# Graph attention layer on Trainium2: 32-column pick matrices, keys repeated by DMA, queries stored split

## The chip, the cores and the metric

One NeuronCore of a Trainium2 chip. The metric is the device time of one execution in microseconds (us). Engines: PE (TensorE), DVE (VectorE), ACT (ScalarE), POOL (GpSimd), SP (SyncE, which here only issues DMAs).

## The reference, cut to what matters

Inputs: x of 6250 x 512 (f32), and 106,250 edges `src`, `dst`, sorted by `dst` (17 edges to a node on average).

```
q, k, v = (h @ Wq), (h @ Wk), (h @ Wv)             # each as (n, 8 heads, 64)
e    = einsum('ehd,ehd->eh', k[src], q[dst]) / 8
m    = segment_max(e, dst)
ex   = exp(e - m[dst]);  z = segment_sum(ex, dst)
a    = segment_sum((ex / z[dst]) * v[src], dst)    # (n, 512)
x1   = layernorm(h + a @ Wo) * ln1_g + ln1_b
y    = layernorm(x1 + relu(x1 @ W1 + b1) @ W2 + b2) * ln2_g + ln2_b
out  = layernorm(x + y)
```

## The kernel before

The program runs in stages with a barrier between them. (1) The edge lists are read, and each block of 128 edges (a tile, 840 of them) gets its runs: stretches of edges with the same `dst`. A run's key is its number in the tile plus 16 times the tile's place in its group. (2) The projection stage: 49 tiles of 128 nodes. PE turns x and makes q, k and v from high and rest parts (36 matmuls a tile, L381), ACT evacuates them (`evacuate`, L401), SP stores them to `q_rows` and `kv_rows` (`store`, L325). Beside it DVE counts tiles and runs for each node, a chain of dependent instructions, and for each node tile POOL fetches a row of starts (`fetch`, L523). For the first 18 tiles DVE has two further instructions (`hit`, `run_dst`). (3) The edge stage, on which the change bears. (4) A stage that carries sums over tile borders, and (5) the output stage over 49 node tiles.

The edge stage goes by groups of 8 tiles (1024 edges), 105 groups, with three buffers (slots) for nearly everything. A general version stands in the same file for inputs where a tile has 16 runs or more; it isn't taken here. In the step for group c each engine follows an order written out by hand:

- POOL gathers for group c+1 the query rows of the group's 128 possible runs (`gather_queries`, L931) and eight times 128 rows of k and v, 4 KB each (`gather`, L940), and multiplies v by its weights for tiles 1, 3 and 5 of group c-1 (`weigh`, L948).
- PE spreads the keys over all partitions by a matmul with ones ("k", L1053); "x" expands the run's queries to the edges: the 0/1 matrix `expand` times the high and the rest part of q, two matmuls of 512 columns into one of two banks (L1064, L1066); "T" and "B" turn the scores and the peaks (L1074, L1082); "s" and "e" are the sums over the edges of a run, an f32 matmul of `pick` with the weighed v (L1093) and a small one for z and m (L1095), for group c-1 and group c-2. `pick` has 128 columns for each tile, so a tile's matmul writes all 128 rows of the bank.
- DVE multiplies k by the expanded q ("p", L1129), reduces over a head ("r", L1141), does the two scans for the maximum ("scans", L1150, L1155), subtracts ("subtract", L1166, L1168), makes the pick matrices ("picks", L1175), weighs tile 7 (L1183), and takes the rest part of the next queries ("split", L1134).
- ACT makes `expand` from the spread keys in two instructions for each half (L982, L986), copies the high part of the queries (L993), does the exponential (L1024), weighs tiles 0, 2, 4 and 6 in eight activations each (L1003), and evicts the sums (L1011, L1013).
- SP loads keys and breaks and stores the sums.

The two orders that matter most, on PE and on DVE (x3 is the expansion of tile 3 of the group c; e3 the sums of tile 3 of group c-2, s0 the sums of tile 0 of group c-1):

```
PE:  x0 x1 T e3 x2 B x3 k0 e4 x4 e5 k1 x5 e6 x6 e7 x7 s0 s1 s2
DVE: p0 copy p1 scans r0 p2 r1 subtract p3 r2 p4 r3 picks p5 r4 p6 r5 weigh p7 r6 split r7
```

x(n) waits for product n-2, which frees its bank; p(n) waits for x(n).

## Time and profile before

| | |
|---|---|
| median of 3 runs | 2914.06 us (2911.03 to 2916.51) |
| span of the profiled execution | 2900.8 us |
| busy PE / DVE / POOL / ACT | 2475.7 (85%) / 2474.3 (85%) / 1951.6 (67%) / 1535.6 us (53%) |
| edge stage | about 494 to 2250 us |
| DMA | 623 MB, mean 215 GB/s |

The profile is of one execution. A row of a list of groups names line, engine, operation, output<-inputs, shapes and count, then busy us, the mean ns of one, and the idle time of the engine ahead of them with what ended it ("issue": nothing that the profile shows). PE is a matmul, PEld a weight load; f32 matmuls stand as two. A row of a timeline gives start and length in us, engine, line and operation, xcount of merged instructions, and in brackets the idle time ahead of it and its releaser. A row of a table of windows gives the stretch, its length, the busy us (x instructions) of PE, PEld, DVE, ACT and POOL, the granted share of TensorE's clock (1.00 is 2.4 GHz, 0.50 is 1.2 GHz), the DMA engines' busy share, and GB/s.

### The profile page before, as it was taken

Reading aid. Unit: us, or ns where it says so; the run is one execution under the profiler, and the core shown is the slowest. Engines: PE = TensorE matmul, PEld = TensorE weight load, DVE = VectorE, ACT = ScalarE, POOL = GpSimd, SP = SyncE. Lnnn points to the kernel's source line nnn. Section 1 sums busy time; section 2 is a strip of 40 time slices with the busy share of each in tenths; the row PEclk is TensorE's granted clock in tenths of the full one; section 3 lists DMA queues with packets and bytes.
Section 4 is the critical chain, followed back from the end, with each engine's and each line's share of the span. In section 5 each row is a group of like instructions: output and inputs, shape, how many; then the busy total and the mean of one; then the engine's idle time right before and its main releaser. Section 6 shows DMA issues by size and latency. Waiting matters only on the chain. (4 is left out here: it accounts for less than half of the span.)

```text
span 2900.8 us, 44997 instructions
## 1 busy us (share of the span) xinstructions
PE 2475.7 (85%) x9333; PEld 1524.7 (53%) x9333; DVE 2474.3 (85%) x4881; ACT 1535.6 (53%) x4794; POOL 1951.6 (67%) x2132
## 2 busy tenths in 40 slices
PE   4999997888988899898898898898999557877776
PEld 2888885444555555555555555555555334444443
DVE  7997775898998898899999998988988469898987
ACT  1222222666766677667667676676677013333333
POOL 2111112887888888888888888888886058888886
PEclk9999998899999999999999999999999579999998
DMA  5333333888888888888888888888886243333332
GB/s 144 126 135 125 132 129 133 296 281 272 283 279 277 279 277 282 277 283 280 282 276 283 283 283 280 276 287 283 285 270 215 75 114 124 128 110 128 114 124 81
DMA packets 221821, 623.12 MB, mean 215 GB/s; under 512 B 31048, under 2 KB 47605, under 8 KB 221693
## 3 DMA queue, kind: packets, MB, share of 16 engines
q0 software_dynamic: 138768, 484.59, 50.3%
q1 hardware_dynamic: 82925, 137.36, 13.9%
q14 instruction: 113, 0.93, 0.1%
q8 instruction: 15, 0.25, 0.0%
HBM read 549.16 MB, written 85.79 MB: 219 GB/s over the span
## 5 line engine op out<-in xcount | busy, mean ns | idle before, releaser
L940 POOL DMA_INDIRECT kv<-kv_rows,idx x840 | 945.0, 1125 | 218.3 <-issue 200.6
L1093 PE MATMUL bank<-wv,pick 128*128 128x512 f32 x1680 | 936.0, 643 | 2.6 <-POOL wv L948 2.6
L1003 ACT ACTIVATE wv<-kv,zm 128x64 f32<-128x64 f32 x3360 | 833.7, 336 | 10.9
L1129 DVE TENSOR_TENSOR prod<-kv,bank 128x512 f32<-128x512 f32 x840 | 570.2, 679 | 137.2 <-PE bank L1066 89.6
L1141 DVE TENSOR_REDUCE score<-prod 128x8 f32<-128x512 f32 x840 | 565.4, 673 | 22.8 <-issue 22.8
L1095 PEld LDWEIGHTS bank<-zm,pick 128*128 128x128 f32 x1680 | 334.9, 199 | 435.4 <-issue 435.4
L1064 PE MATMUL bank<-q_g,expand 128*128 128x512 f32 x840 | 420.6, 501 | 80.5 <-DVE q_g L1134 56.2
L982 ACT ACTIVATE away<-bank,minus_p 128x512 bf16<-128x512 f32 x210 | 142.8, 680 | 500.2 <-PE bank L1053 500.2
L948 POOL TENSOR_TENSOR wv<-kv,zm 128x512 f32<-128x512 f32 x315 | 338.5, 1075 | 18.7 <-ACT zm L1024 10.9
L1066 PE MATMUL bank<-q_g,expand 128*128 128x512 f32 x840 | 348.1, 414 | 0.0
L1093 PEld LDWEIGHTS bank<-wv,pick 128*128 128x128 f32 x1680 | 299.9, 199 | 83.6 <-issue 27.4
L526 POOL DMA_INDIRECT row_of<-starts_rows,tile_i x49 | 49.0, 1001 | 395.0 <-DVE tile_f L455 395.0
L1095 PE MATMUL bank<-zm,pick 128*128 128x16 f32 x1680 | 252.4, 226 | 0.0
L1064 PEld LDWEIGHTS bank<-q_g,expand 128*128 128x128 f32 x840 | 167.4, 199 | 133.1 <-issue 92.7
L1561 PE MATMUL bank<-wo_sb,aT 128*128 128x512 f32 x392 | 179.0, 600 | 2.6 <-ACT aT L1580 2.6
L1066 PEld LDWEIGHTS bank<-q_g,expand 128*128 128x128 f32 x840 | 169.9, 202 | 4.9
L931 POOL DMA_INDIRECT q_f<-q_rows,q_idx x105 | 108.1, 1029 | 86.0 <-POOL idx L928 81.9
L1568 PE MATMUL bank<-w_sb,hT 128*128 128x512 f32 x196 | 98.0, 623 | 61.1 <-ACT hT L1617 61.1
L986 ACT ACTIVATE expand<-away 128x512 fp32r<-128x512 bf16 x210 | 132.6, 631 | 22.5
L1175 DVE TENSOR_TENSOR pick<-iota_row,runs_g 128x1024 f32<-128x1024 f32 x105 | 143.8, 1370 | 0.0
L1134 DVE TENSOR_TENSOR q_g<-q_f,q_g 128x512 fp32r<-128x512 f32 x105 | 129.0, 1229 | 16.9 <-ACT q_g L993 16.9
L1183 DVE TENSOR_TENSOR wv<-kv,zm 128x512 f32<-128x512 f32 x105 | 132.7, 1263 | 3.0 <-PE bank L1093 2.8
(222 smaller groups left out, 3800.4 us busy)
## 6 DMA issues: line engine op xcount, KB each, us to landing
parts<-part_sb SPq DMA_DIRECT2D x105, 264.0 KB, 5.4
kv_rows<-kv_out SPq DMA_DIRECT2D x49, 512.0 KB, 2.9
kv<-kv_rows,idx POOLq DMA_INDIRECT x840, 5.7
xt<-in_x_dram SPq DMA_DIRECT2D x49, 256.0 KB, 3.2
q_rows<-q_out SPq DMA_DIRECT2D x49, 256.0 KB, 2.0
x_one<-in_x_dram SPq DMA_DIRECT2D x49, 256.0 KB, 2.8
x_two<-in_x_dram SPq DMA_DIRECT2D x49, 256.0 KB, 3.8
out_dram<-o_sb SPq DMA_DIRECT2D x49, 256.0 KB, 2.1
```

The lines of the kernel that those rows point to most:

```text
L940: g.indirect_dma_start(out=kv[a.slot][:, j, :], out_offset=None, in_=kv_rows[:, :], in_offset=bass.IndirectOffsetOnAxis(ap=idx[a.slot][:, ...
L948: g.tensor_tensor(out=heads(wv[j][:, :]), in0=heads(kv[b.slot][:, j, DM:2 * DM]), in1=zm[b.slot][:, j, 0:H].unsqueeze(2).to_broadcast([P, ...
L982: act.activation(away[h][:, :], KEY[:, :], ACT.Abs, bias=minus_p[:, 0:1]).then_inc(away_ready, 1)
L1003: last = act.activation(wv[j][:, cols], kv[b.slot][:, j, DM + h * DK:DM + (h + 1) * DK], ACT.Copy, scale=zm[b.slot][:, j, h:h + 1])
L1064: pe.matmul(EXPANDED[j % 2][:, :], expand[c.slot][h][:, m * P:(m + 1) * P], q_g[c.slot][:, 0:DM], start=True, stop=False)
L1066: pe.matmul(EXPANDED[j % 2][:, :], expand[c.slot][h][:, m * P:(m + 1) * P], q_g[c.slot][:, DM:2 * DM], start=False, stop=True).then_inc(ex ...
L1093: pe.matmul(SUMS[b.half][:, :], pick[b.slot][:, j, :], wv[j][:, :], start=j == 0, stop=j == GT - 1).then_inc(sums_done, 1)
L1095: pe.matmul(SMALL[b.half][:, 0:2 * H], pick[b.slot][:, j, :], zm[b.slot][:, j, :], start=j == 0, stop=j == GT - 1).then_inc(zsum_done, 1)
L1129: v.tensor_tensor(out=prod[(c.slot * GT + j) % 3][:, :], in0=kv[c.slot][:, j, 0:DM], in1=EXPANDED[j % 2][:, :], op=ALU.mult).then_inc(prod ...
L1141: v.tensor_reduce(out=score[c.slot][:, j, :], in_=heads(prod[(c.slot * GT + j) % 3][:, :]), axis=AX.X, op=ALU.add).then_inc(score_done, 1)
L1175: v.tensor_tensor(out=pick[b.slot][:, :, :], in0=iota_row[:, :].unsqueeze(1).to_broadcast([P, GT, P]), in1=runs_g[b.slot][:, :, 0:1].to_br ...
L1561: last = pe.matmul(bank[2 + qa][:, :], aT[qa][:, c, :], wo_sb[:, c, :], start=c == 0, stop=c == 3)
```

## The change

In the projection stage the scaled queries are also stored split: ACT copies them to the rounded format (high part), POOL subtracts (rest part), and SP stores both as rows of 1024 to a new table `q_pairs`. The query gather of the edge stage reads these rows of 4 KB, so that nothing is split there.

In the edge stage:

- The keys of two tiles (256) come by DMA, repeated over 32 partitions for each pair of tiles, and DVE compares them with the partition's number: one `tensor_scalar` of 256 columns makes `expand` for a group. The spread matmuls and the four activations on ACT go. The expansion of a tile then uses only the 32 partitions of its pair (`window`).
- `pick` has 32 columns for each tile, and a tile's sums go to the 32 rows of its pair's window in the bank. Tiles are taken in the order 0 2 4 6 1 3 5 7, and the sums by pairs of tiles, which lie in different windows.
- POOL only gathers. The six later turns are weighed by ACT, the first two by DVE, which reads the weights from a bank where ACT writes a second exponential. ACT copies the indices for the gathers, two groups ahead. ACT's order in a step: indices, both exponentials, first weighing, eviction, the other five weighings.
- A slot's gathers wait for products and weighings of its last group, no longer for its sums.

```diff
+                        act.wait_ge(q_ready, t + 1)
+                        if late:
+                            act.wait_ge(pair_stored[par], 8 * nth(t, par) - 16)
+                        act.activation(q_split[par][:, 0:DM], q_out[par][:, :], ACT.Copy).then_inc(q_high_ready, 1)
...
+                        sp.wait_ge(q_rest_ready, t + 1)
+                        sp.dma_start(q_pairs[rows_at(t), :], q_split[par][:, :].bitcast(f32)).then_inc(pair_stored[par], 16)
...
+                    def rest_queries(t, par):
+                        g.wait_ge(q_high_ready, t + 1)
+                        g.sem_inc(go, 1)
+                        if not isinstance(t, int) or t >= 2:
+                            g.wait_ge(pair_stored[par], 8 * nth(t, par) - 16)
+                            g.sem_inc(go, 1)
+                        g.tensor_tensor(out=q_split[par][:, DM:2 * DM], in0=q_out[par][:, :],
+                                        in1=q_split[par][:, 0:DM].bitcast(f32), op=ALU.subtract).then_inc(q_rest_ready, 1)
...
+            ORDER = tuple(range(0, GT, 2)) + tuple(range(1, GT, 2))
+            DVE_TURNS, ACT_TURNS = (0, 1), (2, 3, 4, 5, 6, 7)
+            ND, NA = len(DVE_TURNS), len(ACT_TURNS)
...
+            def window(j):
+
+                return slice(j // 2 * 2 * FEW, (j // 2 + 1) * 2 * FEW)
...
-                            sp.wait_ge(key_spread, a.s * 2 - 2 * (NSLOT - 1))
-                        sp.dma_start(key_row[a.slot][:, :], key_rows[ds(a.tiles(0), GT), :].rearrange(
-                            "t e -> (t e)").unsqueeze(0)).then_inc(key_in[a.slot], 16)
+                            sp.wait_ge(expand_ready, a.s - (NSLOT - 1))
+                        sp.dma_start(key_b[a.slot][:, :], key_rows[ds(a.tiles(0), GT), :].rearrange(
+                            "(i h) e -> i (h e)", h=2).unsqueeze(1).to_broadcast([GT // 2, 2 * FEW, 2 * P])).then_inc(
+                                key_in[a.slot], 16)
...
+                    def gather(a, n, top):
+
                         if a.past(NSLOT):
-                            g.wait_ge(sums_done, a.tiles(j + 1 - NSLOT * GT))
...
+                            past = a.s - (NSLOT - 1)
+                            if n == 0:
+                                g.wait_ge(prod_done, past * GT)
+                                g.sem_inc(issue, 1)
+                                g.wait_ge(wv_dve, past * ND)
+                                g.sem_inc(issue, 1)
+                            if n in ACT_TURNS and ACT_TURNS.index(n) % 2 == 0:
+                                g.wait_ge(wv_act, past * NA - NA + (ACT_TURNS.index(n) + 2))
+                                g.sem_inc(issue, 1)
+                        g.indirect_dma_start(out=kv[a.slot][:, n, :], out_offset=None, in_=kv_rows[:, :],
+                                             in_offset=bass.IndirectOffsetOnAxis(ap=idx[a.slot][:, ORDER[n], 0:1], axis=0),
+                                             bounds_check=top, oob_is_err=False).then_inc(kv_in[a.slot][n], 16)
...
+                    def copy_indices(a):
+
                         if a.past(NSLOT):
...
+                            act.wait_ge(prod_done, a.tiles(-(NSLOT - 1) * GT))
+                        act.activation(q_idx[a.slot][:, :], run_nodes[:, ds(a.s, 1)], ACT.Copy).then_inc(idx_ready, 1)
...
+                    def exps(b):
+                        act.wait_ge(below_ready, b.s + 1)
+                        if b.past(NSLOT):
+                            act.wait_ge(zsum_done, b.tiles(-(NSLOT - 1) * GT))
+                        act.activation(zm[b.slot][:, :, 0:H], below_peak[b.slot][:, :, :], ACT.Exp).then_inc(z_ready, 1)
+                        if b.past(1):
+                            act.wait_ge(wv_dve, b.s * ND)
+                        act.activation(WEIGHT[:, 0:GT * H], below_peak[b.slot][:, :, :].rearrange("p t h -> p (t h)"),
+                                       ACT.Exp).then_inc(weight_ready, 1)
...
+                    def expand_queries(c, n):
+                        j = ORDER[n]
+                        rows, cols = window(j), slice(j % 2 * P, j % 2 * P + P)
+                        if n == 0:
+                            pe.wait_ge(expand_ready, c.s + 1)
+                            pe.sem_inc(pe_turn, 1)
+                            pe.wait_ge(q_in[c.slot], c.landed)
+                            pe.sem_inc(pe_turn, 1)
+                        if c.past(1) or n >= 2:
+                            pe.wait_ge(prod_done, c.tiles(n - 1))
+                            pe.sem_inc(pe_turn, 1)
+                        pe.matmul(EXPANDED[n % 2][:, :], expand[c.slot][rows, cols], q_pair[c.slot][rows, 0:DM],
                                   start=True, stop=False)
-                        pe.matmul(EXPANDED[j % 2][:, :], expand[c.slot][h][:, m * P:(m + 1) * P], q_g[c.slot][:, DM:2 * DM],
+                        pe.matmul(EXPANDED[n % 2][:, :], expand[c.slot][rows, cols], q_pair[c.slot][rows, DM:2 * DM],
                                   start=False, stop=True).then_inc(expanded, 1)
...
-                    def sums(b, j):
-                        for tiles, weighed in ((ACT_TILES, wv_act), (POOL_TILES, wv_pool), (DVE_TILES, wv_dve)):
-                            if j in tiles:
-                                pe.wait_ge(weighed, b.s * len(tiles) + (tiles.index(j) + 1))
-                        if j == 0:
+                    def sums(b, pair):
+
+                        turns = (2 * pair, 2 * pair + 1)
+                        if pair == 0:
                             pe.wait_ge(pick_ready, b.s + 1)
                             pe.wait_ge(m_ready, b.s + 1)
                             if b.past(2):
                                 pe.wait_ge(part_ready, b.s * 2 - 2)
-                        pe.matmul(SUMS[b.half][:, :], pick[b.slot][:, j, :], wv[j][:, :], start=j == 0,
-                                  stop=j == GT - 1).then_inc(sums_done, 1)
-                        pe.matmul(SMALL[b.half][:, 0:2 * H], pick[b.slot][:, j, :], zm[b.slot][:, j, :], start=j == 0,
-                                  stop=j == GT - 1).then_inc(zsum_done, 1)
+                            pe.wait_ge(wv_dve, b.s * ND + ND)
+                        else:
+                            pe.wait_ge(wv_act, b.s * NA + 2 * pair)
+                        for n in turns:
+                            j = ORDER[n]
+                            pe.matmul(SUMS[b.half][window(j), :], pick[b.slot][:, j, :], wv[n][:, :], start=j % 2 == 0,
+                                      stop=j % 2 == 1).then_inc(sums_done, 1)
+                        for n in turns:
+                            j = ORDER[n]
+                            pe.matmul(SMALL[b.half][window(j), 0:2 * H], pick[b.slot][:, j, :], zm[b.slot][:, j, :],
+                                      start=j % 2 == 0, stop=j % 2 == 1).then_inc(zsum_done, 1)
 
                     def step(i, k):
-                        a, b, c, e = Group(i, k, 1), Group(i, k, -1), Group(i, k, 0), Group(i, k, -BEHIND)
...
-                        plan = "x0 x1 T e3 x2 B x3 k0 e4 x4 e5 k1 x5 e6 x6 e7 x7 s0 s1 s2"
+                        b, c, e = Group(i, k, -1), Group(i, k, 0), Group(i, k, -BEHIND)
+
+                        plan = "x0 x1 T e2 x2 B x3 e3 x4 x5 x6 s0 x7 s1"
...
+                    def make_expand(a):
+                        v.wait_ge(key_in[a.slot], a.landed)
+                        if a.past(NSLOT):
+                            v.wait_ge(expanded, a.tiles(-(NSLOT - 1) * GT))
+                        v.tensor_scalar(out=expand[a.slot][:, :], in0=key_b[a.slot][:, :], scalar1=row_of_p[:, 0:1],
+                                        scalar2=None, op0=ALU.is_equal).then_inc(expand_ready, 1)
...
+                        wide = [P, GT // 2, 2, 2 * FEW]
                         if b.past(NSLOT):
                             v.wait_ge(zsum_done, b.tiles(-(NSLOT - 1) * GT))
-                        v.tensor_tensor(out=pick[b.slot][:, :, :], in0=iota_row[:, :].unsqueeze(1).to_broadcast([P, GT, P]),
-                                        in1=runs_g[b.slot][:, :, 0:1].to_broadcast([P, GT, P]),
+                        v.tensor_tensor(out=pick[b.slot][:, :, :].rearrange("p (i h) c -> p i h c", h=2),
+                                        in0=iota_row[:, :].rearrange("p (i c) -> p i c", c=2 * FEW).unsqueeze(2).to_broadcast(wide),
+                                        in1=runs_g[b.slot][:, :, 0:1].rearrange("p (i h) o -> p i h o", h=2).to_broadcast(wide),
...
+                    def weigh(b, n):
+
+                        j = ORDER[n]
+                        v.wait_ge(weight_ready, b.s + 1)
                         if b.past(1):
-                            v.wait_ge(sums_done, b.tiles(j + 1 - GT))
-                        v.tensor_tensor(out=heads(wv[j][:, :]), in0=heads(kv[b.slot][:, j, DM:2 * DM]),
...
+                            v.wait_ge(sums_done, b.tiles(n + 1 - GT))
+                        v.tensor_tensor(out=heads(wv[n][:, :]), in0=heads(kv[b.slot][:, n, DM:2 * DM]),
+                                        in1=WEIGHT[:, j * H:(j + 1) * H].unsqueeze(2).to_broadcast([P, H, DK]),
                                         op=ALU.mult).then_inc(wv_dve, 1)
...
-                        plan = "p0 copy p1 scans r0 p2 r1 subtract p3 r2 p4 r3 picks p5 r4 p6 r5 weigh p7 r6 split r7"
+                        plan = "p0 copy p1 scans r0 p2 r1 subtract p3 r2 p4 picks r3 p5 w0 r4 p6 w1 r5 p7 r6 expand r7"
```

## Rows read from the trace of the kernel before

**Rows 1.** Table of windows, edge stage (columns as told above).

```profile
500.00:2200.00 1700.00, 1523.81 (x5276) 875.99 (x5277) 1538.61 (x2455) 1171.58 (x4055) 1389.91 (x1437) 0.94 0.84 281
```

**Rows 2.** Line 940, the k and v gathers: ns min/median/max; idle by ender.

```profile
L940 POOL DMA_INDIRECT kv<-kv_rows,idx x840: 984/999/2038, 494.2 to 2224.5; - x168
...
  issue: 200.6, 785
```

**Rows 3.** Timeline, POOL.

```profile
1203.00 0.99 POOL L940 DMA_INDIRECT kv<-kv_rows,idx  x1 [0.30 <-issue]
...
1209.46 1.05 POOL L948 TENSOR_TENSOR wv<-kv,zm 128x512 f32<-128x512 f32 x1
```

**Rows 4.** Table of windows, a stretch of gathers one after the other.

```profile
505.00:510.00 5.00, 4.18 (x8) 1.61 (x7) 4.83 (x9) 1.46 (x3) 3.68 (x4) 0.50 1.02 397
```

**Rows 5.** Timeline, DVE.

```profile
1218.23 0.69 DVE L1129 TENSOR_TENSOR prod<-kv,bank 128x512 f32<-128x512 f32 x1 [0.39 <-PE bank L1066]
...
1219.55 0.40 DVE L1150 TENSOR_TENSOR_SCAN up<-breaks_g,bank 64x128 f32<-64x128 f32 x1
...
1220.33 0.65 DVE L1141 TENSOR_REDUCE score<-prod 128x8 f32<-128x512 f32 x1
...
1221.50 0.67 DVE L1141 TENSOR_REDUCE score<-prod 128x8 f32<-128x512 f32 x1
1222.10 0.20 DVE L1166 TENSOR_TENSOR below_peak<-score,bank 128x64 f32<-128x64 f32 x1
...
1222.36 0.67 DVE L1129 TENSOR_TENSOR prod<-kv,bank 128x512 f32<-128x512 f32 x1
...
1224.75 1.22 DVE L1175 TENSOR_TENSOR pick<-iota_row,runs_g 128x1024 f32<-128x1024 f32 x1
```

**Rows 6.** Waits over the whole span: us in total, times, longest.

```profile
DVE prod L1129 <- issue: 43.1, 25, 4.5
...
DVE score L1141 <- issue: 22.8, 15, 2.9
```

**Rows 7.** Timeline, ACT.

```profile
1213.37 3.92 ACT L1003 ACTIVATE wv<-kv,zm 128x64 f32<-128x64 f32 x16
```

**Rows 8.** Timeline, PE at the full clock.

```profile
1213.83 1.10 PE L1093 MATMUL bank<-wv,pick 128*128 128x512 f32 x2
...
1214.91 1.10 PE L1093 MATMUL bank<-wv,pick 128*128 128x512 f32 x2
...
1217.37 0.50 PE L1064 MATMUL bank<-q_g,expand 128*128 128x512 f32 x1 [1.23 <-DVE q_g L1134]
...
1217.94 0.39 PE L1064 MATMUL bank<-q_g,expand 128*128 128x512 f32 x1
```

**Rows 9.** Timeline, PE and DVE at granted clock 0.50.

```profile
528.44 2.05 PE L1093 MATMUL bank<-wv,pick 128*128 128x512 f32 x2
...
530.58 0.77 PE L1064 MATMUL bank<-q_g,expand 128*128 128x512 f32 x1
...
531.57 0.63 PE L1064 MATMUL bank<-q_g,expand 128*128 128x512 f32 x1
...
531.87 0.69 DVE L1129 TENSOR_TENSOR prod<-kv,bank 128x512 f32<-128x512 f32 x1 [4.48 <-issue]
```

**Rows 10.** Timeline, PE, a wait; then table of windows, two falls.

```profile
582.10 0.24 PE L1082 MATMUL bank<-ident,peak 64*128 64x64 f32 x1 [1.46 <-DVE peak L1155]
...
584.10:587.50 3.40, 3.40 (x9) 1.91 (x7) 2.63 (x5) 2.78 (x10) 2.79 (x3) 0.50 0.73 226
1167.70:1177.90 10.20, 10.20 (x21) 5.39 (x20) 6.16 (x11) 6.83 (x21) 8.44 (x9) 0.50 0.84 276
```

**Rows 11.** Timeline, PE, matmuls of 8 rows; table of windows, same stretch.

```profile
2285.22 3.13 PE L1302 MATMUL bank<-keep,head_of 8*128 8x420 f32 x4 [10.75 <-DVE keep L1346]
...
2285.00:2302.00 17.00, 16.78 (x24) 8.13 (x25) 7.71 (x10) 0.00 (x0) 0.00 (x0) 0.50 0.00 0
```

**Rows 12.** Timeline, POOL, projection stage.

```profile
159.17 1.00 POOL L526 DMA_INDIRECT row_of<-starts_rows,tile_i  x1 [7.68 <-DVE tile_f L455]
```

More of the change, by code:

```diff
@@ L68, in build @@
         q_rows = dram("q_rows", [N, DM])
+        q_pairs = dram("q_pairs", [N, 2 * DM])
         kv_rows = dram("kv_rows", [N, 2 * DM])
@@ L272, in build @@
             kv_out = [sb(f"kv_out{i}", [P, 2 * DM], f32, st) for i in range(2)]
+            q_split = [sb(f"q_split{i}", [P, 2 * DM], f32r, st) for i in range(2)]
             below = sb("below", [P, TILES], f32, st)
@@ L291, in build @@
             kv_stored = [sem(f"kv_stored{i}") for i in range(2)]
+            q_high_ready, q_rest_ready = sem("q_high_ready"), sem("q_rest_ready")
+            pair_stored = [sem(f"pair_stored{i}") for i in range(2)]
             tile_ready = sem("tile_ready")
@@ L929, in gather_queries @@
                         g.wait_ge(idx_ready, a.s * 2 + 2)
                         g.sem_inc(issue, 1)
-                        g.indirect_dma_start(out=q_f[a.slot][:, :], out_offset=None,
-                                             in_=q_rows[:, :],
+                        if a.past(NSLOT):
+                            g.wait_ge(expanded, a.tiles(-(NSLOT - 1) * GT))
+                            g.sem_inc(issue, 1)
+                        g.indirect_dma_start(out=q_pair[a.slot][:, :].bitcast(f32), out_offset=None,
+                                             in_=q_pairs[:, :],
@@ L955, in step @@
                             gather_queries(a, top)
[L956 to L962 removed]
+                            for n in range(GT):
+                                gather(a, n, top)
@@ L970, in _ @@
                         gather_queries(first, top)
-                        for j in range(GT):
-                            gather(first, j, top)
+                        for n in range(GT):
+                            gather(first, n, top)
                         run_steps(g, lambda i, k: step(i, k, top))
@@ L1123, in _ @@
                 def _(v):
-                    def product(c, j):
-                        v.wait_ge(kv_in[c.slot][j], c.landed)
-                        v.wait_ge(expanded, c.tiles(j + 1))
-                        if c.past(1) or j >= 3:
-                            v.wait_ge(score_done, c.tiles(j - 2))
-                        v.tensor_tensor(out=prod[(c.slot * GT + j) % 3][:, :], in0=kv[c.slot][:, j, 0:DM],
-                                        in1=EXPANDED[j % 2][:, :], op=ALU.mult).then_inc(prod_done, 1)
@@ L1132, in split_queries, with product @@
-                    def split_queries(a):
-                        v.wait_ge(q_high, a.s + 1)
-                        v.tensor_tensor(out=q_g[a.slot][:, DM:2 * DM], in0=q_f[a.slot][:, :],
-                                        in1=q_g[a.slot][:, 0:DM].bitcast(f32), op=ALU.subtract).then_inc(q_split, 1)
-                    def reduce(c, j):
-                        v.wait_ge(prod_done, c.tiles(j + 1))
-                        if j == 0 and c.past(NSLOT):
+                    def product(c, n):
+                        v.wait_ge(kv_in[c.slot][n], c.landed)
+                        v.wait_ge(expanded, c.tiles(n + 1))
+                        if c.past(1) or n >= 3:
+                            v.wait_ge(score_done, c.tiles(n - 2))
+                        v.tensor_tensor(out=prod[(c.slot * GT + n) % 3][:, :], in0=kv[c.slot][:, n, 0:DM],
+                                        in1=EXPANDED[n % 2][:, :], op=ALU.mult).then_inc(prod_done, 1)
@@ L1195, in step @@
                                 reduce(c, int(p[1]))
-                            if p == "split" and a.exists:
-                                split_queries(a)
+                            if p == "expand" and a.exists:
+                                make_expand(a)
                             if not b.exists:
```

173 lines of the change are left out of this document (55 added, 118 removed).

## The prediction

> **What bounds the kernel now.** I read the table of windows first. From 500 to 2200 us, the edge stage, the four engines are 82 to 91% busy (ScalarE 69%), DMA 84%, the granted clock 0.94 [rows 1]. Busy shares this close don't name a bound, so I took the pace of one thing that happens a fixed number of times: the 840 gathers of k and v start between 494.2 and 2224.5 us [rows 2]. Eight belong to a group, so 105 groups take 1730 us, 16.6 us (over 104) each. Then the timeline of GpSimd. It has hardly a wait for another engine: the idle time ahead of the gathers is its own issuing, 200.6 us in 785 pieces [rows 2]. A gather takes 0.99 us and 0.30 ahead of it, one of the three multiplications 1.05 [rows 3]. 8 x 1.30 + 3 x 1.2 = 14.0, and the query gather, the two copies of indices ahead of it with the wait for them, and gathers that are held up make the other 2.6. GpSimd sets the pace; the reader should see that DVE (91%) and PE (90%) stand right behind it.
>
> **The change, part by part.**
>
> GpSimd loses the three multiplications and the two copies and the wait for them: 9 x 1.30 = 11.7 us a group. It is no longer the bound. Its new waits (products and both DVE turns of the slot's last group, ScalarE's turns by pairs) end about a step before the data are wanted; queued behind them are only the later gathers.
>
> DMA: a group moves 8 x 128 rows of 4 KB (4.19 MB), some 70 query rows (0.15 MB, now twice that), 0.27 MB of results, 0.03 of breaks, and 128 key rows of 512 B (0.07) in place of one of 2 KB: 4.9 MB. At the 397 GB/s of an early stretch, where the gathers follow one another, that is 12.2 us [rows 4]; at 281 GB/s over a share of 0.84 [rows 1] it is 14.5. I take 13; beside a longer step it is hidden. SyncE's key load waits for the comparison instead of the spread matmul; queued behind it are the breaks load and a store, both with a step of slack.
>
> DVE: a product or a reduction is 0.60 us start to start, both scans 0.78, both subtractions 0.26 [rows 5]. The pick matrix (1.22 us for 1024 columns [rows 5]) shrinks to 256 columns, about 0.3. The split of the queries (0.6) goes; the comparison for the expansion matrix comes, 256 columns, 0.3 by the pick matrix. One weighing becomes two, each with one PSUM input like the product: 1.2. Sum: 16 x 0.60 + 0.1 + 0.78 + 0.26 + 0.3 + 0.3 + 1.2 = 12.6 us of own work. DVE also stands still without a releaser 43.1 + 22.8 us [rows 6], 0.6 a group, hidden today. So 13.2 at least.
>
> ScalarE: four weighings become six, 16 activations of 64 columns in 3.92 us [rows 7], so 48 in 11.7; two exponentials, the eviction and two copies of indices 1.6 more. 13.3 us, it doesn't end last. The expansion's four activations and the query copy are gone from it.
>
> PE: a tile's two sums cost 1.08 us start to start; an expansion has its slot of 0.57 us, and from its start to the start of its product are 0.86 us [rows 5, 8]. The spread of keys goes (0.7 a group). The 32-row expansion streams the same 512 columns; I leave its price. The 32-column sums of a pair lie in different column windows. Their price is in no row: between 2.16 us a pair (nothing overlaps) and 1.08 (everything does). Each f32 product is two matmuls of one window in a row, of which only the middle two of four can overlap: I take 1.6. A gain below 1.08 is excluded, as a tile alone streams that long.
>
> What decides is the order written out on PE and DVE. On PE, s0 (first pair of sums) stands ahead of x7 and waits for both DVE weighings; w1 is followed on DVE by r5 (0.6) alone, then p7, which wants x7. So DVE stands still 0.1 + 1.6 + 0.86 - 0.6 = 2.0 us in each step. Behind p7 come s1 and then x0, which waits for the comparison ("expand", between r6 and r7): 0.4 more before p0. e2 ahead of x2 and e3 ahead of x4: 0.4 together. Step at full clock: 13.2 + 2.0 + 0.4 + 0.4 = 16.0 us. With pairs of 1.08 the same walk gives 15.0, with 2.16 it gives 18.0 (waits of 2.5, 0.6, 0.7, 0.9).
>
> The clock. Between x6 and s0 DVE does picks, r3, p5, w0, r4, p6 and w1, 3.9 us, and PE has only x6 to do: it idles 3.3 us in every step. Today's idle times are shorter, and even so the clock falls: after 1.46 us of idle it stood at 0.50 for 3.4 us, elsewhere for 10.2 us, PE 100% busy meanwhile [rows 10]. And from 2285 to 2302 us PE was 99% busy with matmuls of 8 rows and the granted clock stayed at 0.50 [rows 11]. The expansions become matmuls of 32 rows; I take it that they too do little to raise the clock. At 1.2 GHz a tile's sums take 2.14 us, an expansion's slot 0.99, and 1.29 us pass from its start to its product [rows 9]. The same walk with pairs of 3.2 us: waits of 4.0 (p7), 2.1 (p0), 0.3 (p1), 2.6 (p2), 2.9 (p4), step 25.1 us; with pairs of 2.15 it is 20.9. A microsecond at the low level thus loses 1 - 16.0/25.1 = 0.36. A fall in each step that lasts 3.4 us costs 1.2, one of 10.2 us costs 3.7. I take 8.5, toward the long end because of rows 11: 3.1 us. Step 16.0 + 3.1 = 19.1, 2.5 more than today, times 105: +263 us.
>
> Projection stage: ScalarE gets a copy of 0.6 us a tile beside 36 matmuls, hidden. SyncE's store of the pair waits for GpSimd's subtraction; behind it is the next x load, which has most of a tile's time. GpSimd's subtraction (1.05) shares ports with DVE, whose chain of counts runs without a pause through the first 18 tiles: the fetches that it releases come 8.68 us apart (1.00 + 7.68 idle) [rows 12]. Between 0 and 1.05 us for each of the 18, I take half: 8 us.
>
> Profiled execution: 2900.8 + 263 + 8 = 3172; the median of the runs lies 13.3 above the span: 3185 us.
>
> **The rivals.**
>
> The clock holds, or is back at once (on the other side: faster). Place: the 3.3 us before s0. It decides where the fall costs a step less than 0.6 us, or pairs overlap fully: step 15.0 to 16.2, (16.6 - 15.0) x 105 less and 8 more: 2754 to 2880. For it: the clock averages 0.94 today although PE waits in every step [rows 1], and GpSimd really is relieved. Against: [rows 10, 11].
>
> Short falls, 3.4 us or less in work: step 16.7 to 17.9, 2930 to 3060.
>
> The clock stays at 1.2 GHz through the stage, since neither 32-row matmuls nor overlapped sums raise it: step 20.9 to 25.1, 3374 to 3815. For it: [rows 11], and from 505 to 510 us, where PE was 84% busy and the clock at 0.50 [rows 4]. Against: with today's full-row sums among the expansions it came back each time, the average being 0.94 [rows 1].
>
> The change doesn't do what it says: windows of 32 columns run one after the other. Then 18.0 at full clock, and about 19.3 to 20.7 with falls of 3.4 to 6.8 us, 3205 to 3350: inside the forecast's range.
>
> **How the numbers follow.** Forecast (falls of middling length, step 18.0 to 21.0, 3070 to 3385, overlap or not) 0.38; short falls 0.20; clock down throughout 0.17; clock holds 0.20; within 0.2%, step 16.5 to 16.6, 0.05. The first three are slower, 0.75 together; a measurement of this kernel tells 0.2% from no change. Below 2840 lies half of "clock holds", above 3560 half of "down throughout": range 2840 to 3560.
>
> **What would show it.** Right: gathers no longer back to back and GpSimd about 60 to 70% busy; DVE waiting for the expansion before p7 above all, about 2 us each; PE idle ahead of s0 over 3 us; granted clock 0.7 to 0.8 in the stage. Wrong: clock above 0.9 (then 16.0 us a step or less); a pair of sums at 1.1 us or at 2.2; DVE without waits (then ScalarE or DMA at 13 to 14.5 would set the pace, and I misread the order); DVE's comparison or weighing far over 0.3 and 0.6.

## The result, and the profile after

The changed kernel takes 3326.33 us (median of 4 runs, 3306.68 to 3346.72), the kernel before 2912.55: ratio 1.140, 95% interval 1.130 to 1.150. The profiled execution has a span of 3345.0 us against 2900.8, 444.2 more. I cut both spans at the first and last gather of k and v and at the first gather of the output stage:

| us | before | after | difference |
|---|---|---|---|
| to the first gather (projection and tables) | 494.2 | 530.1 | +35.9 |
| edge stage, first to last gather | 1730.3 | 2071.5 | +341.2 |
| to the output stage's first gather | 111.9 | 138.2 | +26.3 |
| output stage | 564.4 | 605.2 | +40.8 |

The last row goes with the execution and not with the change: the output stage's code is untouched, it takes 564 to 569 or 604 to 608 us whatever was edited, and the totals show two such groups too, 3307 us twice and 3346 twice for the changed kernel, near 2908 or near 2947 for the kernel before. The edge stage doesn't differ with it (2071.5 us here, 2071.6 in e5 below, whose output stage took 565). So below I compare the edge stage of one profile with that of another.

The tables of windows, the edge stage as in [rows 1], and its end:

```profile
core 0: us, PE busy (x) PEld busy (x) DVE busy (x) ACT busy (x) POOL busy (x), PEclk, DMA share, GB/s
500.00:2200.00 1700.00, 1301.03 (x4174) 480.68 (x4173) 1075.00 (x2111) 1043.97 (x4441) 770.02 (x771) 0.50 0.69 243
2200.00:2700.00 500.00, 366.50 (x1193) 136.93 (x1193) 300.11 (x607) 292.96 (x1238) 181.51 (x184) 0.51 0.61 210
```

GpSimd fell from 82 to 45%, as the change means it to, and everything else fell too: DVE 91 to 63%, DMA 0.84 to 0.69. TensorE fell from 90 to 77%. No engine is nearer to its limit than before; all wait. The granted clock is 0.50 where it was 0.94: from 514.6 to 2637.7 us it never left the lower level. Who waits for whom, over the whole span (against [rows 6]):

```profile
POOL kv L972 <- DVE wv L1194: 869.8, 102, 14.3
ACT zm L1020 <- DVE below_peak L1172: 754.3, 105, 11.8
DVE prod L1132 <- PE bank L1068: 586.0, 354, 2.6
PE bank L1099 <- DVE wv L1194: 275.5, 105, 2.7
```

GpSimd and ScalarE wait for VectorE, VectorE for TensorE's expansions, and TensorE for VectorE's weighings: a loop between two engines. One step shows it, VectorE first, then TensorE:

```profile
1222.26 0.69 DVE L1132 TENSOR_TENSOR prod<-kv,bank 128x512 f32<-128x512 f32 x1 [2.65 <-PE bank L1068]
...
1223.46 0.35 DVE L1139 TENSOR_SCALAR expand<-key_b,row_of_p 128x256 fp32r<-128x256 bf16 x1
...
1225.66 0.69 DVE L1132 TENSOR_TENSOR prod<-kv,bank 128x512 f32<-128x512 f32 x1 [1.26 <-PE bank L1068]
...
1229.16 0.69 DVE L1132 TENSOR_TENSOR prod<-kv,bank 128x512 f32<-128x512 f32 x1 [0.72 <-PE bank L1068]
...
1233.68 0.69 DVE L1132 TENSOR_TENSOR prod<-kv,bank 128x512 f32<-128x512 f32 x1 [1.79 <-PE bank L1068]
1234.28 0.42 DVE L1183 TENSOR_TENSOR pick<-iota_row,runs_g 128x256 f32<-128x256 f32 x1
```

```profile
1219.07 1.92 PE L1099 MATMUL bank<-wv,pick 128*32 128x512 f32 x4 [2.63 <-DVE wv L1194]
1220.78 0.29 PE L1103 MATMUL bank<-zm,pick 128*32 128x16 f32 x4
1221.00 0.79 PE L1066 MATMUL bank<-q_pair,expand 32*128 32x512 f32 x1
1221.60 0.62 PE L1068 MATMUL bank<-q_pair,expand 32*128 32x512 f32 x1
1222.15 1.92 PE L1099 MATMUL bank<-wv,pick 128*32 128x512 f32 x4
...
1224.35 0.91 PE L1066 MATMUL bank<-q_pair,expand 32*128 32x512 f32 x2 [0.20 <-issue]
...
1225.62 0.42 PE L1076 MATMUL bank<-ident,score 128*64 128x128 f32 x1
```

The waits of 2.65, 1.26, 0.72 and 1.79 us stand ahead of p7, p0, p2 and p4. TensorE idles 2.63 us until w1 is done, then the pair s0 runs for 1.93 us (1219.07 to 1221.00), then x7, and only then p7. 1.93 us for a pair at 1.2 GHz, against 2.14 for one tile [rows 9], means that the two windows of 32 columns run side by side (e4 tests this). The last two lines show the same of the rows: x0 and x1, which use different windows of 32 rows, take 1.27 us together (1224.35 to 1225.62), where one expansion takes 1.15 (1221.00 to 1222.15). The step is 19.3 us, but 24 to 25.6 in each sixth, where the written-out loop turns round: mean 20.1.

### The profile page after: what moved, and what is told of

It is laid out like the page before. It is cut to its first block and busy times, and to the rows that moved or that the text cites. A ratio compares the mean times of both kernels' runs of the same rounds, so it can differ in the third digit from the quotient of the medians.

```text
span 3345.0 us, 45044 instructions
## 1 busy us (share of the span) xinstructions
PE 2571.3 (77%) x9123; PEld 1251.0 (37%) x9123; DVE 2393.8 (72%) x4986; ACT 1680.4 (50%) x6313; POOL 1567.5 (47%) x1656
## 3 DMA queue, kind: packets, MB, share of 16 engines
q1 hardware_dynamic: 103631, 169.72, 14.8%
## 5 line engine op out<-in xcount | busy, mean ns | idle before, releaser
L1012 ACT ACTIVATE wv<-kv,zm 128x64 f32<-128x64 f32 x5040 | 1223.7, 337 | 0.0
L1099 PE MATMUL bank<-wv,pick 128*32 128x512 f32 x1680 | 804.5, 1058 | 281.9 <-DVE wv L1194 275.5
L1066 PE MATMUL bank<-q_pair,expand 32*128 32x512 f32 x840 | 509.3, 779 | 218.9 <-DVE prod L1132 171.3
L1068 PE MATMUL bank<-q_pair,expand 32*128 32x512 f32 x840 | 410.4, 623 | 0.0
L1103 PEld LDWEIGHTS bank<-zm,pick 128*32 128x32 f32 x1680 | 154.5, 177 | 559.6 <-issue 559.6
L1066 PEld LDWEIGHTS bank<-q_pair,expand 32*128 32x128 f32 x840 | 195.2, 283 | 329.6 <-issue 306.4
L1068 PEld LDWEIGHTS bank<-q_pair,expand 32*128 32x128 f32 x840 | 225.2, 330 | 0.0
L1565 PE MATMUL bank<-x1T,w_sb 128*128 128x128 f32 x784 | 128.0, 331 | 76.1 <-ACT x1T L1592 76.1
L1565 PEld LDWEIGHTS bank<-x1T,w_sb 128*128 128x128 f32 x784 | 117.5, 238 | 87.5 <-issue 76.5
L1194 DVE TENSOR_TENSOR wv<-kv,bank 128x512 f32<-128x512 f32 x210 | 142.6, 680 | 0.0
L1506 POOL TENSOR_TENSOR rstd<-mv,half_neg 128x1 f32<-128x1 f32 x147 | 116.7, 794 | 16.7 <-DVE mv L1677 15.1
L1103 PE MATMUL bank<-zm,pick 128*32 128x16 f32 x1680 | 123.6, 224 | 0.0
```

The source lines that it names most:

```text
L1012: last = act.activation(wv[n][:, cols], kv[b.slot][:, n, DM + h * DK:DM + (h + 1) * DK], ACT.Copy, scale=zm[b.slot][:, ORDER[n], h:h + 1])
L1066: pe.matmul(EXPANDED[n % 2][:, :], expand[c.slot][rows, cols], q_pair[c.slot][rows, 0:DM], start=True, stop=False)
L1068: pe.matmul(EXPANDED[n % 2][:, :], expand[c.slot][rows, cols], q_pair[c.slot][rows, DM:2 * DM], start=False, stop=True).then_inc(expanded, 1)
L1099: pe.matmul(SUMS[b.half][window(j), :], pick[b.slot][:, j, :], wv[n][:, :], start=j % 2 == 0, stop=j % 2 == 1).then_inc(sums_done, 1)
L1103: pe.matmul(SMALL[b.half][window(j), 0:2 * H], pick[b.slot][:, j, :], zm[b.slot][:, j, :], start=j % 2 == 0, stop=j % 2 == 1).then_inc(zsu ...
L1194: v.tensor_tensor(out=heads(wv[n][:, :]), in0=heads(kv[b.slot][:, n, DM:2 * DM]), in1=WEIGHT[:, j * H:(j + 1) * H].unsqueeze(2).to_broadca ...
```

## The experiments

All but the last are edits of the changed kernel. "Stage" is from the first to the last gather, "step" the median from one making of the pick matrices to the next and "clock" the granted one, both from 600 to 2200 us. e2, e3 and e4 were executed once, e1, e5, e6, e7 and e11 twice.

| run | stage | step, median | clock | total |
|---|---|---|---|---|
| before | 1730.3 | 16.6 | 0.94 | 2912.6 |
| changed kernel | 2071.5 | 19.3 | 0.50 | 3326.3 |
| e1 full rows | 1781.0 | 16.05 | 0.82 | 3009.7 |
| e2 fill, 128 rows | 1902.4 | 17.2 | 0.77 | 3131.5 |
| e3 fill, 32 rows | 2247.7 | 20.9 | 0.50 | 3485.8 |
| e4 same window | 2229.8 | 20.7 | 0.75 | 3509.8 |
| e5 one column | 2071.6 | 19.3 | 0.50 | 3296.6 |
| e6 x7 first | 1756.3 | 16.55 | 0.50 | 3002.8 |
| e7 twelve | 2021.0 | 19.3 | 0.50 | 3275.3 |
| e8 zeros between | 1678.9 | 16.4 | 0.74 | 2914.2 |
| e9 compare early | 1553.8 | 14.4 | 0.79 | 2752.4 |
| e10 e2 behind x2 | 1576.1 | 14.3 | 0.78 | 2772.9 |
| e11 window rows | 1645.7 | 15.9 | 0.50 | 2849.1 |
| b1 sums ahead (before) | 1735.3 | 16.6 | 0.94 | 2912.4 |

**e1, what keeps the clock down.** The expansion multiplies all 128 rows, so that the sum over the rows takes in other windows and the output is another; length and number of the matmuls are the same.

```
- expand[c.slot][rows, cols], q_pair[c.slot][rows, 0:DM]
+ expand[c.slot][:, cols], q_pair[c.slot][:, 0:DM]      (and the same for DM:2 * DM)
```

> The 16 expansion matmuls of a group take all 128 rows of the comparison matrix and of the queries instead of the 32 of their window, so the scores come from sums of four rows (the result is another one); count, columns and order stay. Theory A (matmuls of few rows don't bring the clock back, as with the 8-row matmuls of the kernel before): the granted clock of the edge stage goes from 0.50 to 0.8 or more, the step from 19.3 us to 15.0 to 16.5, the run to about 2870 to 3050 us. Theory B (the idle time ahead of s0, or PE being idle a quarter of the time, keeps the clock down): clock 0.50, step 19.3 within 0.1, run 3300 to 3350 us. Theory C (the 32-column sums don't count): as B.

As theory A had it: ratio 1.034 (1.027 to 1.040), clock 0.82, and the stage 290.5 us shorter, for matmuls over four times the rows. TensorE waited longer ahead of s0 than before the edit, and the clock still came back again and again:

```profile
1299.20 1.92 PE L1099 MATMUL bank<-wv,pick 128*32 128x512 f32 x4 [3.11 <-DVE wv L1194]
```

So the idle time alone doesn't hold the clock down. The number of rows in use does part of it. What got shorter are the waits ahead of p0, p2 and p4 (medians of the stage 0.90, 0 and 0 us, where they were 1.29, 0.72 and 1.78); the one ahead of p7 is still 2.65, since the pair s0 behind TensorE's idle time runs at 1.2 GHz here too in two steps of three.

**e2 and e3, idle time against rows.** Six matmuls of 256 columns fill the wait ahead of s0, over 128 rows in one, over 32 in the other; their result goes to a part of a bank that nobody reads.

```
- x5 x6 s0 x7 s1
+ x5 x6 f f f f f f s0 x7 s1
+ pe.matmul(TURNS[:, 256:512], ident[0:R, :], first_dst[0:R, 0:256], start=True, stop=True)
```

> Six f32 matmuls of 128 rows and 256 columns into unused columns of the TURNS bank are added between x6 and s0, 0.85 us each at 1.2 GHz and 0.43 at 2.4, so that PE has no idle time there; the result is unchanged. If the clock stays at 0.50, 5.1 us of work stand in an idle time of 2.6 and the step grows to about 21.8 us (3580 us). Theory A and B alike: the clock comes up to 0.8 or more and the step is 15 to 16.5 us. Theory C (narrow sums the cause) would have the clock up only in part.

> The same six added matmuls with 32 rows. Theory A: they don't count, the clock stays at 0.50 in nearly all of the stage, the step grows to about 21.8 us, the run to about 3580 us. Theory B (idle time alone): the clock comes up as with 128 rows, step 15 to 16.5 us.

The tables of windows of e1, e2 and e3:

```profile
600.00:2200.00 1600.00, 1114.49 (x4610) 457.16 (x4606) 1159.17 (x2306) 1170.68 (x4980) 827.05 (x831) 0.82 0.80 281
```

```profile
600.00:2200.00 1600.00, 1340.91 (x5356) 694.88 (x5355) 1084.77 (x2158) 1094.90 (x4657) 772.41 (x781) 0.77 0.75 264
```

```profile
600.00:2200.00 1600.00, 1449.29 (x4532) 661.27 (x4531) 931.09 (x1829) 935.23 (x3950) 650.26 (x657) 0.50 0.63 222
```

The same matmuls at the same place: clock 0.77 with 128 rows, 0.50 with 32. TensorE was busy for 91% of the time in e3 and stayed at 0.50, for 70% in e1 and had 0.82. Being busy didn't bring the clock back here, being busy on many rows did. As work on the path, neither pays as well as e1, and e2's step of 17.2 us is longer than the 15 to 16.5 that I had expected.

**e4, do the windows run side by side?** The tiles go in their own order, so that the two of a pair of sums share a window.

```
- ORDER = tuple(range(0, GT, 2)) + tuple(range(1, GT, 2))
+ ORDER = tuple(range(GT))
```

> Tiles are taken in the order 0 to 7, so the two tiles of a pair lie in one window of 32 columns and their sums can't run at the same time; nothing else changes. If the overlap of windows is what makes a pair 1.93 us at 1.2 GHz, a pair now takes 3.6 to 4.3 us. Theory A: sums of 128 rows are then denser in time, and the clock is up in part of the steps, mean 0.5 to 0.8, step 19 to 27 us. Theory B: clock 0.50, step 25 to 28 us. If a pair stays at 1.93 us the overlap is not between windows.

```profile
1314.99 3.62 PE L1099 MATMUL bank<-wv,pick 128*32 128x512 f32 x4 [2.63 <-DVE wv L1194]
1318.41 0.39 PE L1103 MATMUL bank<-zm,pick 128*32 128x16 f32 x4
1318.73 0.79 PE L1066 MATMUL bank<-q_pair,expand 32*128 32x512 f32 x1
```

At the lower level the pair takes 3.74 us (1314.99 to 1318.73) in place of 1.93: the windows do overlap in the changed kernel, almost to the full. And with the same 32-row expansions the clock was 0.75 here: sums that run one after the other give TensorE twice the time on 128 rows. So neither small expansions alone nor idle time alone hold it at 0.50; overlapped sums together with them do. One reserve: the order of the tiles also puts x0 and x1 into one window of rows, so that they too run one after the other in e4. Six more matmuls of 32 rows one after the other raised nothing in e3, which speaks for the sums as the cause, but no run changes the sums alone.

**e5, the projection stage.** GpSimd subtracts one column in place of 512; the rest part of the queries is otherwise zero.

```
- g.tensor_tensor(out=q_split[par][:, DM:2 * DM], in0=q_out[par][:, :], ...
+ g.tensor_tensor(out=q_split[par][:, DM:DM + 1], in0=q_out[par][:, 0:1], ...
```

> GpSimd's subtraction in the projection stage takes one column of 512 (the rest part of the stored queries is zero but for one column, so that part of the result is left out); ScalarE's added copy and the added store stay. Theory A: the 36 us that the edge stage starts later (first gather at 530.1 against 494.2) come from GpSimd's 1.29 us subtraction holding up VectorE, whose copies of the counts take 1.97 us in place of 0.17: the copies fall to under 0.3 us, the first 18 tiles go back from 10.5 to about 8.7 us each, the first gather comes at 494 to 502, and the total is 3290 to 3312 us. Theory B: the added store of 512 KB a tile and ScalarE's added copy do it: the first gather stays at 522 to 531 and the total at 3320 or more.

Theory A: the first gather comes at 497.6 us, 32.5 of the 35.9 are back, with ScalarE's copy and the added store still there. VectorE's copies of the counts from 100 to 300 us show the way it goes; the first answer is of the changed kernel (ns min/median/max, first and last start), the second of e5 (busy, mean ns, idle time before):

```profile
L467 DVE COPY counts<-cnt x20: 1775/1972/1980, 107.1 to 298.2; 128x2 f32<-128x2 f32 x13, 128x2 f32 x7
```

```profile
L467 DVE COPY counts<-cnt 128x2 f32<-128x2 f32 (+1 forms) x24 | 6.6, 276 | 2.3 <-DVE cnt L466 1.2
```

A copy of two columns lasts 1.97 us when a 1.3 us subtraction of 512 columns on GpSimd stands beside it, and 0.28 us on the mean when that is one column.

**e6, the order.** One item of TensorE's order is put back to where it stands in the kernel before: x7 ahead of s0.

```
- x0 x1 T e2 x2 B x3 e3 x4 x5 x6 s0 x7 s1
+ x0 x1 T e2 x2 B x3 e3 x4 x5 x6 x7 s0 s1
```

> Only TensorE's order is changed: x7 is issued ahead of s0. Theory A: of the step of 19.3 us the 2.65 us ahead of VectorE's product p7 are the pair of sums s0 (1.93 us at 1.2 GHz), which x7 must stand behind; with x7 first they go, the step is 17.0 to 17.8 us, and over 105 steps the total falls by 160 to 240 us, to 3090 to 3170 us. Theory B: the pair only moves its hold-up: x0 of the next step comes after both pairs, VectorE stands ahead of p0 and p1 for as long, and the total stays within 40 us of 3326. The granted clock stays at 0.50 for both.

The stage is 315.2 us shorter, at a clock of 0.50 throughout. That is more than either theory gave. The wait ahead of p7 (2.65) is gone and nothing takes its place; those ahead of p0, p2 and p4 stay (1.27, 0.78, 1.78):

```profile
1218.50 0.63 PE L1068 MATMUL bank<-q_pair,expand 32*128 32x512 f32 x1
1220.23 2.03 PE L1099 MATMUL bank<-wv,pick 128*32 128x512 f32 x8 [1.10 <-DVE wv L1194]
1221.94 0.40 PE L1103 MATMUL bank<-zm,pick 128*32 128x16 f32 x8
1222.77 0.91 PE L1066 MATMUL bank<-q_pair,expand 32*128 32x512 f32 x2 [0.43 <-issue]
```

```profile
1220.10 0.68 DVE L1146 TENSOR_REDUCE score<-prod 128x8 f32<-128x512 f32 x1
1220.69 0.68 DVE L1132 TENSOR_TENSOR prod<-kv,bank 128x512 f32<-128x512 f32 x1
```

TensorE does x7 in the time in which it would stand anyway, and idles 1.10 us ahead of the sums, not 2.63.

Why the hold-up doesn't move on to p0, as theory B had it, stands in the x8. With x7 out from between them, s0 and s1 are neighbours, and the four matmuls of the two pairs, each in a window of its own, run side by side: 2.03 us for both pairs, where each took 1.93. From the start of s0 to the start of the next x0 are 5.28 us in the changed kernel (1219.07 to 1224.35) and 2.54 here (1220.23 to 1222.77); that difference of 2.7 is the whole gain of the median step. Some 1.15 of it is the slot of x7 and the rest, about 1.6, the second pair under the first, an estimate from these lines. No run separates the two, so the gain is that of moving x7 together with what the move lets run side by side.

The steps at which the loop turns fell too, from about 24.8 to 19.6 us, which is where the surplus over the 2.75 us of the other steps comes from. Moving one item in a written order thus brings back 315 of the 341 us. But e1 brings back 290 with that item left where it is, so the 341 are no sum of separate causes. The change takes about 2 us of busy time a step off VectorE (median 14.8 to 12.8) and puts 6.4 us of waits on it; e1 and e6 each take off some 2.6 to 3 of those, which is as much as the step had grown.

**e7, the turns of the loop.**

```
- UNROLL = NSLOT * 2
+ UNROLL = NSLOT * 4      (and self.round counts 4 rounds a turn)
```

> The loop over the steps of the edge stage is written out twelve steps a turn in place of six, on every engine; nothing else is changed. Theory A: the 7 to 9 us that VectorE stands at each turn of the loop (16 turns, 137 us in all) are the price of the jump itself: half as many turns, 60 to 70 us less in the stage, total 3255 to 3270 us. Theory B: they are the price of reading the instructions of one turn, by their number: a stop at a turn gets twice as long or such stops come in the middle too, and the total stays within 15 us of 3326.

Theory A, short of its 60 to 70 us: 50.5 us less in the stage, 6 long steps in place of 15, each as long as before (23.7 to 25.0). The price belongs to the turn. In later runs it shrank or was gone without an edit to the loop (e8 and e11 have no long step); what sets it I can't say.

**e8, a wide matrix that computes the same.** The expansion matrix has 1024 columns and 128 rows, cleared once; each group writes only the windows by four comparisons of 32 rows. With e6's order.

```
- expand[a.slot][:, :] <- key_b[a.slot][:, :] == row_of_p      (128 x 256, one)
+ for j in 0, 2, 4, 6: expand[a.slot][window(j), j * P:(j + 2) * P] <- key_b[a.slot][window(j), :] == row_of_p
```

> The expansion matrix is 128 rows high and zero but for the 32 rows of each tile's window (four comparisons of 32 rows and 256 columns a group, into a tensor cleared once), so that each expansion multiplies all 128 rows and computes the same; x7 stands ahead of s0 as in the run that changes the order alone. Theory A: the rows decide the clock and the two changes add up: a granted clock of 0.8 or more in the stage, VectorE's own work 13.2 + 0.75 us, nothing ahead of p7, a step of 14.8 to 16.2 us and a total of 2890 to 3010 us. Theory B: the three further comparisons stand on the path of VectorE and with the loop turns set the step: 17 to 18 us, total 3080 to 3180 us. Theory C: x7 ahead of s0 lengthens the idle stretch of TensorE ahead of the sums, the clock goes down and stays there as in the changed kernel: step over 18.5 us, total over 3230 us.

Ratio 0.998 (0.992 to 1.004): the whole loss is gone, with the 37.6 us of the projection still in it. That is within theory A's total, at a lower clock (0.74) and a longer step (16.4 us) than it named. The gains of e1 and e6 don't add up (290 and 315 alone, 393 together), though they shorten different waits. VectorE's busy time grew by 1.1 us a step (median 13.9), as four comparisons of 32 rows take 1.5 us from start to start of the next instruction where the one of 128 rows takes 0.26, and it still waits 1.17 us ahead of p0 and 1.07 ahead of p2. TensorE now stood 1.59 us ahead of x0, for the comparisons that VectorE makes behind p7:

```profile
1230.84 0.77 PE L1067 MATMUL bank<-q_pair,expand 128*128 128x512 f32 x1 [1.59 <-DVE expand L1142]
```

```profile
1228.77 1.49 DVE L1142 TENSOR_SCALAR expand<-key_b,row_of_p 32x256 fp32r<-32x256 bf16 x4
```

**e9, the comparisons earlier, the subtraction on VectorE.**

```
- r3 p5 w0 r4 p6 w1 r5 p7 r6 expand r7        (VectorE)
+ r3 p5 w0 r4 p6 w1 r5 expand p7 r6 r7
  and rest_queries(t) issued by VectorE ahead of count_tiles, not by GpSimd
```

> The kernel with the 128-row expansion matrix (zeros between the windows) and x7 ahead of s0, with two more edits: VectorE makes the four comparisons ahead of p7 and not behind it, so that x0 of the next step need not stand 1.6 us for them; and VectorE, not GpSimd, subtracts the high part of the stored queries in the projection stage. Theory A: the step falls from 16.2 to 14.6 to 15.4 us (VectorE's own 14.0 plus 0.6 to 1.4 of waits), the first gather comes at 495 to 505 us in place of 531.8, and the total is 2720 to 2810 us, under the kernel before at 2913. Theory B: the gathers' transfers are the next bound; a step moves some 4.85 MB (299 GB/s over 16.2 us), 281 to 300 GB/s is all that the stage has shown over many steps, so the step stays at 16 or more and only the projection's 30 us are won: 2870 to 2890 us.

The median is 2752.38 us (2744.64 to 2761.43), ratio 0.943 (0.933 to 0.952): faster than both kernels, as theory A had it. The first gather comes at 508.2. The table of windows, from 600 to 2000 us:

```profile
600.00:2000.00 1400.00, 1031.53 (x4654) 474.27 (x4652) 1273.79 (x2606) 1181.43 (x5025) 831.81 (x838) 0.80 0.90 323
```

VectorE is busy 91%, and the DMA engines move 323 GB/s: the 281 to 300 of my rival was no limit.

**e10, e2 behind x2.**

```
- x0 x1 T e2 x2 B x3 e3 x4 x5 x6 x7 s0 s1
+ x0 x1 T x2 e2 B x3 e3 x4 x5 x6 x7 s0 s1
```

> The same kernel with TensorE's pair of sums e2 issued behind x2 and not ahead of it. Theory A: the pair is what p2 stands 1.2 us for in low-clock steps; 0.3 to 0.9 us a step go, total 30 to 90 us under the run that has e2 ahead of x2. Theory B: the pair then stands ahead of the turned peaks, the subtraction behind them and p3 are as late as p2 was, and the total is within 15 us.

20 us slower than e9 (2771.72 to 2777.43 against 2744.64 to 2761.43). The step is 0.2 us longer on the mean (15.1 against 14.9); most of that lies at the 15 turns (19.5 to 20.3 us against 16.9 to 19.0), while the median hardly moved. Both theories missed this.

**e11, e9 with the changed kernel's 32 rows.** Its single comparison and its `rows` are back; everything else is e9.

> The same kernel as the one that makes the comparisons early, but with the changed kernel's expansion of 32 rows per tile and its single comparison. Theory A (rows decide the clock, and the clock decides the step once nothing else stands ahead of x7): granted clock 0.50 throughout the stage, the pairs of sums at 1.93 us ahead of p2 and p4 stay on VectorE's path, step 15.8 to 16.5 us, total 2900 to 2990 us, and over 100 us above its sister. Theory B (the clock no longer decides; one comparison in place of four gives 0.75 to 1.0 us a step back to VectorE): step 15.5 or less and within 50 us of its sister.

2849.1 us in both runs, ratio 0.976 (0.963 to 0.988), clock 0.50. So with TensorE's order mended, the comparison earlier and the subtraction on VectorE the changed kernel is some 2% under the kernel before, without the clock: VectorE waits 1.78, 0.80 and 0.65 us a step (ahead of p4, p0 and p2), and nothing ahead of p7. Against e9 the rows are worth 92 us of stage where they were worth 290 in e1; e9 pays for three more comparisons out of that, 1.1 us of VectorE's busy time a step, so the clock itself gives more than 92. The clock, the waits and the step are theory A's; the total came 50 us below its range, with every step at 15.9 us, turns included.

**b1, the kernel before with the item moved the other way.**

```
- x5 e6 x6 e7 x7 s0 s1 s2
+ x5 e6 x6 e7 s0 x7 s1 s2
```

> The kernel before with one item moved: TensorE issues s0 (one tile's sums) ahead of x7 as the changed kernel does, and not behind it. Theory A: the place of s0 costs what stands in it, whatever the kernel: s0 takes 1.08 us at full clock and 2.14 at half here, VectorE stands up to that long ahead of p7, and the step of 16.6 us grows by 0.5 to 1.5 us: total 2965 to 3070 us. Theory B: s0's inputs are ready long before x7 in this kernel, whose VectorE weighs no tile this early, and the sums fit into time in which TensorE stands anyway: total within 20 us of 2913.

Theory B: ratio 0.999 (0.993 to 1.005). e7, s0 and x7 on TensorE, then p7 and p0 on VectorE:

```profile
1225.20 1.02 PE L1093 MATMUL bank<-wv,pick 128*128 128x512 f32 x2
...
1226.19 1.10 PE L1093 MATMUL bank<-wv,pick 128*128 128x512 f32 x2
...
1227.28 0.48 PE L1064 MATMUL bank<-q_g,expand 128*128 128x512 f32 x1
```

```profile
1228.03 0.69 DVE L1129 TENSOR_TENSOR prod<-kv,bank 128x512 f32<-128x512 f32 x1
...
1230.94 0.69 DVE L1129 TENSOR_TENSOR prod<-kv,bank 128x512 f32<-128x512 f32 x1 [0.39 <-PE bank L1066]
```

s0 starts here right behind e7, since its input is ready, and VectorE doesn't stand ahead of p7; the 0.39 us ahead of p0 are those of the kernel before. So the place alone costs nothing here. In the changed kernel it goes together with an input that VectorE itself makes last, two instructions ahead of p7, and with two pairs that could run side by side; two tiles' sums over 128 columns take 2.1 us one after the other here (1225.20 to 1227.28), so b1 doesn't tell which of the two matters more.

## Why the prediction came out as it did

The direction was right, and so was the place named above all others (VectorE ahead of p7). The total, 3326 against 3185, fell into the case that I gave most (0.38). The way to the size was wrong.

- **GpSimd off the path: right.** Busy 45% in the stage (I had written 60 to 70%), its gathers wait for VectorE.
- **Order, waits: right as a mechanism.** I had p7 behind w1, s0 and x7, then p0, p2 and p4; these are the four waits seen (2.65, 1.26, 0.72, 1.79 us). The 0.3 us that I had put ahead of p1 at 1.2 GHz are not there: x0 and x1 run side by side, which I had not looked for. Nor did I see that x7 between s0 and s1 keeps two pairs apart which take 2.03 us together: with x7 first the step is 16.55 us (e6).
- **Pair of sums: mis-sized.** I took 1.6 us at full clock and 3.2 at 1.2 GHz from the argument that only two of four matmuls overlap. It is 1.93 at 1.2 GHz and 1.03 at full clock (medians in e1), and e4 gives 3.74 and 1.95 without overlap. My walk with 2.15 gave a step of 20.9; measured are 19.3, and 20.1 with the turns. "TensorE: Matmul & The Clock Gate", Part 3, of the Trainium skill (column tiles run at the same time) is borne out by 1.93 against 3.74. The drain at changes of tiling mode, which I weighed at 1.2 us a step, can't be told apart in any of these runs; an expansion's slot at 1.2 GHz is 1.15 us between such changes and 1.00 in the kernel before, so little room is left for it.
- **The clock: the step that failed.** I took a fall of 8.5 us in each step, worth 3.1 us, and a clock of 0.7 to 0.8. It stayed at 0.50 for 2123 us, which was the rival that I gave 0.17. Its reason as I wrote it (neither 32-row matmuls nor overlapped sums raise it) is what e1 to e4 show. I had held against it that today's full-row sums brought it back; but with overlap these take half the time, and that I left out. Two errors offset: a clock lower than forecast, and pairs that are shorter. That my step of 19.1 us met the measured 19.3 is luck: the total fell into my forecast's case, and even just below the rival's 3374 to 3815, while the mechanism was the rival's.
- **The clock's share in the loss depends on what else is on the path.** 290 us with s0 ahead of x7 (e1), 92 with the order mended (e11 against e9), three more comparisons paid.
- **VectorE's own work: right.** The comparison has 0.25 us from start to start, pick 0.34, a weighing 0.60. My 0.6 us for its stops without a releaser became 0.8 a step on the mean (20.1 against 19.3), at the turns (e7).
- **Projection: mis-sized.** I said 0 to 1.05 us per tile for 18 tiles and took half, 8 us (half is 9.5); it was 35.9. I had bounded the cost by the length of GpSimd's instruction; the VectorE copy beside it took 1.7 us longer, not 0.5 (e5).
- **Not foreseen:** 26 us behind the last gather, where the last groups still run at 0.50. The 41 us of the output stage come and go from one execution to the next; why is open.

## What to carry to other kernels

When two engines feed each other by written-out orders, look for an item that waits for what the other engine made last and stands ahead of what that engine wants next; moving one such item was worth 315 us, about as much as bringing back the clock (290), and part of that came from matmuls of different windows that became neighbours: keep those together. Price a matmul that is made smaller or overlapped also by what it does to the clock of all others: leaving rows unused, or zeros in them, isn't the same, and zeros that keep 128 rows in use (e9) put the kernel 97 us ahead of the 32-row form (e11) although they cost three more comparisons. And work moved to an idle engine may hold up a short instruction of a busy one for longer than it lasts itself.

## What the runs showed of the hardware

- The granted clock went with the rows in use, not just the busy time: the same six matmuls a step gave 0.77 with 128 rows and 0.50 with 32 (e2, e3), and expansions over 128 rows in place of 32 gave 0.82 in place of 0.50 with 3.11 us idle in each step (e1). TensorE was busy 91% of the time in e3 and 70% in e1.
- Two f32 sums of 32 columns in different windows take 1.93 us together at 1.2 GHz, in the same window 3.74 (e4), and four in four windows 2.03 (e6). Two expansions in different windows of 32 rows take 1.27 us, one 1.15 (changed kernel).
- A VectorE copy of two columns takes 1.97 us beside a GpSimd subtraction of 512 columns, and 0.28 on the mean beside one of one column (e5).
- A turn of a written-out loop of six steps cost up to 6 us over the other steps; half as many turns cost 50 us less (e7). In e8 and e11 no step was lengthened by it, with the same loop.
